# Cross-attention second scans: banks split one and three, values a pair later, first pair scored ahead of its shift

**Trace summary.** How to read it: one execution, slowest core, us unless ns; L and a number is a source line. 1 busy time by engine, 2 the same in 40 slices (tenths; PEclk the granted TensorE clock), 3 DMA queues, 4 the chain that set the end, 5 groups by cost and what they waited for, 6 DMA issues and landing times.

```text
span 348.3 us, 8621 instructions
## 1 busy us (share of the span) xinstructions
PE 300.1 (86%) x3894; PEld 165.7 (48%) x3894; DVE 228.9 (66%) x315; ACT 137.6 (40%) x157; POOL 26.5 (8%) x14
## 2 busy tenths in 40 slices
PE   7988888789999998899987886678988988799786
PEld 3532343346666665436544453235555555444243
DVE  3799999999000003553599999978888888524553
ACT  2312212228878874332311111008777787300220
POOL 2049900000000000000000000000000000000000
PEclk9999999999999999999999999999999999956899
DMA  7971989000000000000000002970000000000000
GB/s 257 423 339 24 218 191 421 2 0 4 2 5 2 4 2 2 0 2 0 2 2 0 2 2 69 411 336 2 2 4 3 4 2 2 2 1 2 0 0 6
DMA packets 2982, 23.92 MB, mean 69 GB/s; under 512 B 513, under 2 KB 1025, under 8 KB 1922
## 3 DMA queue, kind: packets, MB, share of 16 engines
q1 hardware_dynamic: 2658, 23.11, 18.4%
q10 hardware_dynamic: 288, 0.26, 0.3%
HBM read 20.13 MB, written 0.03 MB: 58 GB/s over the span
## 4 chain that ended last, share of the span: by engine, by line
PE 61%; DVE 20%; ACT 11%; issue 5%; DMA 1%; SPq 0%; POOL 0%; DVEq 0%
PE PS L799 11%; ACT probs L353 11%; PE PS L859 10%; DVE row_max L458 8%; DVE b L488 8%; PE PS L777 7%; PE PS L717 5%; PE PS L854 4%; PE PS L770 3%; PE PS L876 3%; PE PS L748 3%; PE PS L793 2%; PE PS L1075 1%; DMA region<-ctx_t 1%; PE PS L1094 1%
## 5 line engine op out<-in xcount | busy, mean ns | idle before, releaser
L458 DVE TENSOR_REDUCE row_max<-PS 128x2 f32<-128x1024 f32 x96 | 110.6, 1218 | 9.0 <-PE PS L799 8.2
L876 PE MATMUL PS<-probs,vall 128*9 128x64 f32 (+1 forms) x1568 | 58.5, 276 | 7.6 <-ACT probs L353 7.6
L353 ACT ACTIVATE probs<-b 128x1024 f32<-128x1024 f32 (+1 forms) x50 | 51.9, 1040 | 32.3 <-DVE b L488 30.5
L488 DVE TENSOR_TENSOR b<-PS,mask_t 128x1024 f32<-128x1024 f32 (+1 forms) x50 | 57.9, 1199 | 9.4 <-PE PS L859 8.9
L799 PE MATMUL PS<-kall,qa 32*128 32x512 f32 (+1 forms) x416 | 53.6, 592 | 9.4 <-issue 7.4
L876 PEld LDWEIGHTS PS<-probs,vall 128*9 128x9 f32 (+1 forms) x1568 | 36.4, 97 | 37.1 <-ACT probs L353 27.8
L353 ACT ACTIVATE probs<-PS 128x1024 f32<-128x1024 f32 (+1 forms) x50 | 47.5, 1004 | 16.2 <-PE PS L859 16.2
L859 PE MATMUL PS<-qa,kall 32*128 32x256 f32 x784 | 50.8, 374 | 0.0
L859 PEld LDWEIGHTS PS<-qa,kall 32*128 32x128 f32 x784 | 38.7, 185 | 2.6
L336 ACT ACTIVATE vall<-PS 128x1024 f32<-128x1024 f32 (+1 forms) x14 | 12.8, 917 | 56.8 <-PE PS L777 56.8
L799 PEld LDWEIGHTS PS<-kall,qa 32*128 32x128 f32 x416 | 18.8, 191 | 28.4 <-issue 22.5
(11 more groups left out here) (169 smaller groups left out, 217.2 us busy)
## 6 DMA issues: line engine op xcount, KB each, us to landing
region<-f1w SPq DMA_DIRECT2D x1, 4608.0 KB, 13.6
region<-f0w SPq DMA_DIRECT2D x1, 4096.0 KB, 12.3
mask_add<-region SPq DMA_DIRECT2D x16, 196.0 KB, 4.2
region<-f1w SPq DMA_DIRECT2D x1, 2304.0 KB, 19.8
region<-mask_in SPq DMA_DIRECT2D x1, 1568.0 KB, 16.2
region<-mask_cols SPq DMA_DIRECT2D x1, 1568.0 KB, 19.4
region<-ctx_t SPq DMA_DIRECT2D x1, 1536.0 KB, 10.1
region<-ctx_t SPq DMA_DIRECT2D x1, 1024.0 KB, 7.0
```

Of the source, the lines that this page charges most:

```text
L353: nc.scalar.activation(probs[:, n % PRING, 0:2 * W].rearrange("p (b n) -> p b n", b=2)[:, :, 0:w], src, ACT.Exp, scale=SCALE).then_inc(p_r ...
L458: nc.vector.tensor_reduce(out=row_max[:, p, 2 * s:2 * s + 2, c], in_=PS[:, b:b + 2, :], axis=AX.X, op=ALU.max).then_inc(a_used, 1)
L488: nc.vector.tensor_tensor(out=open_scores[:, n % 2, 0:2 * w].rearrange("p (r a x) -> p r a x", r=2, a=HG), in0=PS[:, b:b + 2, 0:w].rearran ...
L876: ins = nc.tensor.matmul(PS[RG * g:RG * g + m, 6, W // 2 * s + ha * L:W // 2 * s + hb * L], vall[:, t * NV + (HG * j + ha) * (HD + 1):t * ...
```

**Old kernel.**

- time, median of three runs: 350.36 us
- the profiled execution: its time, its span: 350.13 us, 348.3 us
- TensorE (PE) busy: 300.1 us, 86%
- VectorE (DVE) busy: 228.9 us, 66%
- ScalarE (ACT) busy: 137.6 us, 40%
- mean granted TensorE clock: 0.975
- second scan of layer 0, about: 74 to 132 us
- second scan of layer 1, about: 232 to 300 us

**Reference program.**

```python
# layer 0: x (1, 64, 128) are the latents, ctx (1, 6272, 128)
q = x @ w_q.T; k, v = split(ctx @ w_kv.T)            # 16 heads of 8
attn = softmax(einsum('bhld,bhsd->bhls', q, k) * 8 ** -0.5)
x = x + einsum('bhls,bshd->blhd', attn, v).reshape(1, 64, 128) @ w_out.T + b_out
# then self-attention and 8 experts
# layer 1: the same with biases, and scores where mask == 0 are set to a large negative number
```

**Change tried.**

- The scores of a pair lie in four banks as before, but row group 0 always uses bank 7, and row groups 1 to 3 use banks 4 to 6 and 0 to 2 by turns. Bank 3 holds the sums. ScalarE's exponential (and VectorE's mask addition) of a pair is one instruction of one bank and one of three, where it was two of two banks.
- The scores of pair i wait for the one-bank instruction of pair i-1. The values of pair i-2 follow them, where it was i-1. The buffer of probabilities holds three whole pairs, where it held four halves.
- The mask addition writes into that buffer, and the exponential works in place there.
- The scores of the first pair are computed before the shift is known, and the shift is added after them.
- The four row groups of the values use the four column groups of TensorE, and both tiles add to the same sums, so that the sums are 256 columns wide, where they were 512. The finish then has one copy and four matmuls, where it had two and eight.
- The matmul that spreads the open latents of layer 1 moves from the second scan of layer 0 to its finish.
- `keep_busy` multiplies a weight matrix by 128 columns of keys in fp32, where it was zeros by 512 columns in bf16; between the scans there are 10 of them, where there were 15.
- The first scan of layer 1 starts its ring of banks two banks later.

The core of the diff:

```diff
-PRING = 4
+PRING = 3
...
-        probs = sb("probs", [128, PRING, 2 * W])
-        flat = probs[:, :, :].rearrange("p a b -> p (a b)")
+        probs = sb("probs", [128, PRING, NRG, W])
+        flat = probs[:, :, :, :].rearrange("p i j n -> p (i j n)")
...
-        o_sb = sb("o_sb", [128, W])
+        o_sb = sb("o_sb", [128, HG * L])
...
-        def slot_bank(n):
-            return 2 * (n % 3)
-
-        def ring_bank(place):
-            return 2 * (place % 4)
+
+        def ring_bank(l, place):
+            return 2 * ((place + l) % 4)
+
+
+        ALONE, SUMS = 7, 3
+
+        def three(i):
+            return 4 if i % 2 == 0 else 0
+
+        def parts_of(i):
+            return ((ALONE, 0, 1), (three(i), 1, NRG))
 
...
             def exps(l):
-                for n in range(NB):
-                    b = slot_bank(n)
-                    w = W if n // 2 < NT // 2 else W // 2
-                    if l:
-                        act.wait_ge(masked_ready, n + 1)
-                        src = open_scores[:, n % 2, 0:2 * w].rearrange("p (b n) -> p b n", b=2)
-                    else:
-                        act.wait_ge(s_ps, n + 1)
-                        src = PS[:, b:b + 2, 0:w]
-                    if n >= PRING:
-                        act.wait_ge(pv_done, NB * l + n - PRING + 1)
-                    nc.scalar.activation(probs[:, n % PRING, 0:2 * W].rearrange("p (b n) -> p b n", b=2)[:, :, 0:w], src,
-                                         ACT.Exp, scale=SCALE).then_inc(p_ready, 1)
+                for i in range(NPAIR):
+                    w = W if 2 * i + 1 < NT else W // 2
+                    if l == 0 and i >= PRING:
+                        act.wait_ge(pv_done, i - PRING + 1)
+                    for n, (bank, a, b) in enumerate(parts_of(i)):
+                        dst = probs[:, i % PRING, a:b, 0:w]
+                        act.wait_ge(masked_ready if l else s_ps, 2 * i + n + 1)
+                        nc.scalar.activation(dst, dst if l else PS[:, bank:bank + b - a, 0:w], ACT.Exp,
+                                             scale=SCALE).then_inc(p_ready, 1)
 
...
-                nc.vector.tensor_copy(qshift[:, :], PS[:, 7, 0:HG * L]).then_inc(shift_ready, 1)
+                nc.vector.tensor_copy(qshift[:, :], PS[:, 0, 0:HG * L]).then_inc(shift_ready, 1)
 
             def mask_scores():
                 dve.wait_ge(mask_ready, 2)
-                for n in range(NB):
-                    tiles = min(2, NT - 2 * (n // 2))
-                    b = slot_bank(n)
-                    dve.wait_ge(s_ps, NB + n + 1)
-                    if n >= 2:
-
-                        dve.wait_ge(p_ready, NB + n - 1)
+                for i in range(NPAIR):
+                    tiles = min(2, NT - 2 * i)
                     w = HG * L * tiles
-                    nc.vector.tensor_tensor(
-                        out=open_scores[:, n % 2, 0:2 * w].rearrange("p (r a x) -> p r a x", r=2, a=HG),
-                        in0=PS[:, b:b + 2, 0:w].rearrange("p r (a x) -> p r a x", a=HG),
-                        in1=mask_t[:, None, None, 2 * L * (n // 2):2 * L * (n // 2) + L * tiles].to_broadcast([128, 2, HG, L * tiles]),
-                        op=ALU.add).then_inc(masked_ready, 1)
+                    if i >= PRING:
+                        dve.wait_ge(pv_done, NPAIR + i - PRING + 1)
+                    for n, (bank, a, b) in enumerate(parts_of(i)):
+                        dve.wait_ge(s_ps, NB + 2 * i + n + 1)
+                        nc.vector.tensor_tensor(
+                            out=probs[:, i % PRING, a:b, 0:w].rearrange("p r (a x) -> p r a x", a=HG),
+                            in0=PS[:, bank:bank + b - a, 0:w].rearrange("p r (a x) -> p r a x", a=HG),
+                            in1=mask_t[:, None, None, 2 * L * i:2 * L * i + L * tiles].to_broadcast([128, b - a, HG, L * tiles]),
+                            op=ALU.add).then_inc(masked_ready, 1)
 
...
-                dve.wait_ge(open_ps, 1)
-                nc.vector.tensor_copy(open_t[:, :], PS[:, 7, 0:L]).then_inc(open_ready, 1)
 
             def finish(f):
 
-                dve.wait_ge(pv_done, NB * (f + 1))
-                for h in range(2):
-                    nc.vector.tensor_copy(o_sb[:, W // 2 * h:W // 2 * (h + 1)],
-                                          PS[:, 6, W // 2 * h:W // 2 * (h + 1)]).then_inc(osb_ready, 1)
+                dve.wait_ge(pv_done, NPAIR * (f + 1))
+                nc.vector.tensor_copy(o_sb[:, :], PS[:, SUMS, 0:HG * L]).then_inc(osb_ready, 1)
+                if f == 0:
+                    dve.wait_ge(open_ps, 1)
+                    nc.vector.tensor_copy(open_t[:, :], PS[:, 0, 0:L]).then_inc(open_ready, 1)
                 dve.wait_ge(oT_ps, f + 1)
-                normalise(PS[0:L, 7, 0:NH * (HD + 1)])
+                normalise(PS[0:L, 1, 0:NH * (HD + 1)])
 
...
-            def keep_busy(n, bank=6):
+            def keep_busy(n, bank=6, w="wv1"):
                 for _ in range(n):
-                    nc.tensor.matmul(PS[:, bank, :], zeros_b[:, 0:128], zeros_b[:, :], start=True, stop=True, skip_group_check=True)
+                    nc.tensor.matmul(PS[:, bank, 0:T], mat[w], kall[:, 0:T], start=True, stop=True, skip_group_check=True)
 
...
             def between_scans(l):
-                bank = ring_bank(SCORE_AT[l][NA - 3])
-                for left in (2, 1, 0):
+                pe.wait_ge(v_ready, len(V8) * (l + 1))
+                pe.wait_ge(a_used, NA * (l + 1) - 2)
+                pair_scores(0)
+                for left, bank in ((1, 0), (0, 2)):
                     pe.wait_ge(a_used, NA * (l + 1) - left)
-                    keep_busy(5, bank)
+                    keep_busy(5, bank, f"wv{l}")
 
             def shift(l):
-
-                between_scans(l)
-                pe.wait_ge(v_ready, len(V8) * (l + 1))
                 pe.wait_ge(mpart_ready, l + 1)
                 for p in range(2):
-                    ins = nc.tensor.matmul(PS[:, 7, p * 128:(p + 1) * 128], mpart[:, p, :, :].rearrange("p j k -> p (j k)"),
+                    ins = nc.tensor.matmul(PS[:, 0, p * 128:(p + 1) * 128], mpart[:, p, :, :].rearrange("p j k -> p (j k)"),
                                            identb[:, :], start=True, stop=True)
                 ins.then_inc(shift_ps, 1)
 
             def clear_sums():
-                nc.tensor.matmul(PS[:, 6, :], zeros_b[:, 0:128], zeros_b[:, :], start=True, stop=True, skip_group_check=True)
+                nc.tensor.matmul(PS[:, SUMS, 0:HG * L], zeros_b[:, 0:128], zeros_b[:, 0:HG * L], start=True, stop=True,
+                                 skip_group_check=True)
 
             def tiles_of(i):
                 return [t for t in (2 * i, 2 * i + 1) if t < NT]
 
 
 
-            def scores(l, i):
-                banks = [slot_bank(2 * i + j // 2) + j % 2 for j in range(NRG)]
+            def bank_of(i, j):
+                return ALONE if j == 0 else three(i) + j - 1
+
+            def pair_shift(i):
+                n, nt = HG * L, len(tiles_of(i))
+                for j in range(NRG):
+                    ins = nc.tensor.matmul(PS[:, bank_of(i, j), 0:n * nt].rearrange("p (a t l) -> p a t l", a=HG, t=nt), ones_b[rg(j), :],
+                                           qshift[rg(j), :].rearrange("p (a l) -> p a l", a=HG)[:, :, None, :].to_broadcast([RG, HG, nt, L]),
+                                           start=(i > 0), stop=(i == 0), skip_group_check=True)
+                    if i == 0 and j in (0, NRG - 1):
+                        ins.then_inc(s_ps, 1)
+
+            def pair_scores(i):
                 tiles = tiles_of(i)
                 n, nt = HG * L, len(tiles)
-                if i >= 1:
-
-                    pe.wait_ge(masked_ready if l else p_ready, 2 * i - 1)
-                for j in range(NRG):
-                    nc.tensor.matmul(PS[:, banks[j], 0:n * nt].rearrange("p (a t l) -> p a t l", a=HG, t=nt), ones_b[rg(j), :],
-                                     qshift[rg(j), :].rearrange("p (a l) -> p a l", a=HG)[:, :, None, :].to_broadcast([RG, HG, nt, L]),
-                                     start=True, stop=False, skip_group_check=True)
                 for k, t in enumerate(tiles):
                     for j in range(NRG):
-                        ins = nc.tensor.matmul(PS[:, banks[j], 0:n * nt].rearrange("p (a t l) -> p a t l", a=HG, t=nt)[:, :, k, :],
+                        ins = nc.tensor.matmul(PS[:, bank_of(i, j), 0:n * nt].rearrange("p (a t l) -> p a t l", a=HG, t=nt)[:, :, k, :],
                                                kall[rg(j), t * T:(t + 1) * T], qa[rg(j), :].rearrange("p (a l) -> p a l", a=HG),
-                                               start=False, stop=True, skip_group_check=True)
-                        if j % 2 == 1 and t == tiles[-1]:
+                                               start=(i == 0 and k == 0), stop=(i > 0), skip_group_check=True)
```

(84 more changed lines are left out.)

**Predicted.** It took VectorE to bound the masked scan and TensorE the unmasked one; gains of 7.4, 4.8, 1.4 and about 1.0 us summed to 14.6, for a forecast of 336 us, range 330 to 342.

**Outcome.** The kernel now needs 6.1% less time.

The changed kernel takes 328.94 us (median of four runs, 328.38 to 334.58) beside 350.02 us (median of four runs, 349.67 to 351.04) of the kernel before. The ratio is 0.9388, with a 95% interval of 0.9358 to 0.9418. The forecast was 336 us with a range of 330 to 342: the direction was right, the size was not. The profiled execution took 328.76 us, with a span of 327.0 us and a mean granted clock of 1.000, where the kernel before showed 0.975. The executions of either kernel differ by this clock, and a ratio given here leaves out those more than 1.5% above the fastest of their kernel, so it need not be the ratio of the two medians.

What follows compares the result with a forecast made beforehand.

Steps and rivals of the forecast that it cites:

- The unmasked scan: Second scan, layer 0: TensorE becomes the limit at an estimated 2.18 us a pair, where it was 2.38; gain 4.8 us.
- The masked scan: Second scan, layer 1: a pair comes down from 2.69 us to VectorE's own 2.38; gain 7.4 us.
- the values a pair later: End of the second scans: the later values add next to nothing, since the last exponentials run meanwhile.
- Scoring the first pair ahead of its shift: Entry of both second scans: only shift matmuls stay behind the shift; gain 0.7 us a scan, 1.4 together.
- The finish: After the second scans, both layers: half of 16 matmul records and one copy go; gain about 1.0 us.
- the stretch behind the masked scan: From the finish of layer 1 to the end: no change forecast, 0 us.
- the keep-busy matmuls: Their new form, wherever they are used, was counted as neutral, with no term in the sum.

Runs made afterwards that it cites:

- run 17: Not a label but a count ("run 17 times more"): the kernel before, unchanged, in 17 more executions; 349.46 us (344.97 to 353.13).

**Why the prediction missed its range.**

**The main cause of the gain is the loop between the scores and the engine that empties their banks.** Before, the scores of the next pair waited for a half of this pair, and that half was as long as the other: in the unmasked scan a pair took 2.38 us for 1.94 us of ScalarE, in the masked scan 2.69 us for 2.36 us of VectorE. With one bank read first and three behind it, the next scoring runs under the long instruction. The unmasked scan fell to 2.20 us a pair and by 4.40 us in all, the masked one to 2.26 us and by 9.62 us in all: 14.0 us of the 21.3 between the two profiled executions. That the cycle through the banks, and not mainly the wait for the values, set the pace is shown by the kernel before with the values moved a pair later alone: its unmasked pair stayed at 2.38 us, its masked pair went from 2.69 to 2.58 us, 0.11 of the 0.43 us that the whole change brings there, and the time stood at a ratio of 1.0013 (0.9959 to 1.0067). That the later values are needed as well in the masked scan is shown by the changed kernel with values only one pair behind: a masked pair then took 3.15 us (6.29 for two), and the kernel 354.61 us. The new layout of the sums, the early scoring of the first pair and the shorter finish were not tried alone; what is said of them is read from the two profiles.

**The unmasked scan** was forecast to become TensorE's, at an estimated 2.18 us a pair. It did: scoring and values follow each other in 1.19 + 1.01 = 2.20 us, and ScalarE waits 0.26 to 0.56 us. Right in mechanism, and in size: 4.8 us forecast, 4.4 measured.

**The masked scan** was rightly forecast to become VectorE's, with no wait left (0.5 us before 50 additions). The size was off: 7.4 us forecast, 9.6 measured. A pair was taken at 2.38 us, two additions that run back to back in 2.36 us and a little more. That 2.36 us holds one seam where an addition begins before the record of the last one ends: the two are 1.22 us each by their records, 2.44 together. A steady scan has two such seams a pair. The two new shapes add up to 0.678 + 1.745 = 2.42 us by their records, and the pair takes 2.26 us: 0.08 us are hidden at each seam. The Trainium skill says in "Perfetto Trace Analysis", section Optimizing Scalar/DVE Operations, that the profiled latency of such an instruction holds a write acknowledgement that overlaps the next one. The trace shows the overlap, and not what it consists of. Over 24 pairs the 0.12 us between 2.38 and 2.26 are 2.9 us. At the end 0.7 us of it was lost again: the values a pair later were to add next to nothing there, and VectorE waited 2.12 us between its last addition and the copy of the sums, where it had waited 1.39.

**Scoring the first pair ahead of its shift** was forecast at 1.4 us for both scans. From the copy of the shift to the first instruction that reads scores it measured 1.79 to 0.90 and 1.85 to 0.98 us, 1.76 together. **The finish**, forecast at 1.0 us, measured 0.52 + 0.46 = 0.98 us.

**The step that failed most is that the stretch behind the masked scan was carried over unchanged**, with the keep-busy matmuls, whose results nobody reads, counted as neutral. The sum had no term for it, and from the finish of layer 1 to the end the two profiled executions differ by 5.78 us (46.08 to 40.30). The gains of the two scans, their entries and their finishes sum to 16.8 us, and 350.4 - 16.8 = 333.6 us would have lain within the range. In the profiled execution before, TensorE ran there for over 10 us at a granted clock of 0.50, and that was taken for a property of the kernel. The runs speak for one of an execution. From the finish of layer 1 to the end it took 46.1, 45.6, 43.3 and 43.4 us in four profiled kernels that keep the old banks and finish, and the kernel before, run 17 times more on one chip, gave 345.0 to 346.5 us in four executions at mean clocks of 0.985 to 0.990 and 348.9 to 353.1 us in nine at 0.975 and less. The mean clock does not sort them all, since two at 0.984 took 350.0 and 350.2 us, and no execution of the kernel before without a fall was profiled. In the first comparison all four executions before were near 350 us, and three of four after were near 329; the fourth took 334.58 us at a clock of 0.968. That they fell out so is in part luck. In most executions at like clocks the gap is about 16 us: 345.5 to 329.6 (clocks of 0.984 to 0.995), or 350 to 333.2 and 334.58 (0.975 and less). That is near the forecast of 14.6, and most of what is over it is the masked scan.

**What decides over the clock stays open.** Counting the keep-busy matmuls as neutral is borne out as far as few executions can tell: with their old form the changed kernel took 330.19 us, and with the new form alone the kernel before took 351.97 us, with a clock of 0.50 again. A fuller masked scan is not enough: TensorE is busy for 87% of it in the kernel before and for 96% in the changed one, but with it filled to 97% in the kernel before, eight of twelve executions had a mean clock of 0.975 or less. Nor is the shorter finish enough: the changed kernel with values only one pair behind keeps that finish, and in its one execution the clock stood at 0.50 behind the masked scan. Yet the fall came rarely in the changed kernel, with either form of the keep-busy matmuls: 2 of 14 executions at 0.975 or less, against 17 of 32 of the kernel before on the two later occasions. The Trainium skill ("TensorE: Matmul & The Clock Gate", What's actually happening) has the clock set by how busy TensorE has lately been, at one of two levels. The traces show the two levels, 0.50 and 1.00, but not what in the change makes the fall rarer.

**What to carry to other kernels.**

Where a producer waits for part of a buffer to be read, make that first part small and let the long part cover the refill; then move the consumers behind far enough that the order on the producer's queue does not bring the wait back. Split the forecast at the clock: a stretch at half clock in one profile is not a property of the kernel until several executions show it, and a comparison of two kernels should match executions of like granted clock. Sum instructions that will run back to back by their cadence, not by their recorded lengths.

**What the runs showed of the hardware that was not expected.**

The granted clock of one and the same kernel fell in some executions and not in others: the changed kernel ran from 144 to 148 us at 0.69 in one profiled execution and at 1.00 in another. In the kernel before with its masked scan filled, the clock fell to 0.50 behind a stretch in which TensorE had been busy for 97% of 65 us. The two groups of executions of the kernel before, by their clocks, lie about 5 us apart (345.5 and 350 us). VectorE's additions of 512 and 1536 columns overlap by 0.08 us at each seam.
